# Another order of the head, the split weights and the column loads of a spectral-attention and expert kernel

### What is the reference?

```python
def attention(n):                                   # L0_attn_ref
    q, k, v = split(n @ w_qkv.T + b_qkv)            # into 16 heads
    qf, kf, vf = (fft(a)[:, :, :64] * freq for a, freq in (q, k, v))
    scores = sum(real(qf * conj(kf)), over features)       # one for each frequency
    attn = softmax(scores padded with zeros to 512)
    return real(fft_back(attn * vf)) @ w_out.T + b_out
def experts(n):                                     # L0_ffn_ref
    top_vals, top_idx = top_k(n @ router_w, 2)
    g = softmax(top_vals)
    return sum over the 2 experts e of g_e * ((silu(n @ w1[e]) * (n @ w3[e])) @ w2[e])
x = x + layernorm(attention(layernorm(x)))
x = x + layernorm(experts(layernorm(x)))
```

### What was edited?

- The head goes depth first: each of four rounds does the second and third normalisation, logits, top two and (groups 0 and 1) the routing of group g, beside the attention of group g + 1. VectorE now does the tail of `xn2` (3 of 8 tiles) in each round.
- The useless matmuls: 100 at the start stay; 6 stand ahead of the first scores, 6 ahead of the logits of each of the first three groups, and 16 behind the first two expert products; all others go.
- The split of `w13`: GpSimd rounds it in 8 pieces, and VectorE subtracts, in 8 pieces, what GpSimd subtracted in one.
- The columns of the experts' weights are loaded into TensorE's registers one for each tile, in place of 11 at the start of a turn.
- The last turn has 7 tiles, not 8, and `yo` 39 scatters, not 40. The inverted deviations of the first 16 output tiles are taken by ScalarE and VectorE after the last turn, not by a `pow` on GpSimd; their scaling follows there, where four of them were scaled in the last turn.
- The loads of `x` wait only for the first of them. ScalarE has one Sqrt at its start, and its Exp for the weights of the first 16 tiles stands in the third round.

```diff
+USED = 2 * BT[NB - 1] + E - 1
+END = STEP - (LT - USED)
+BY_ACT = 5
+SPLITS = 8
...
-WAIT_START, WAIT_RED, WAIT_ATTENTION, WAIT_OF, WAIT_Z, WAIT_COUNTS = 100, 16, 36, 20, 16, 34
-WAIT_LAST, WAIT_LOW = 16, 10
+WAIT_START, WAIT_STATS, WAIT_RED, WAIT_ATTENTION, WAIT_OF, WAIT_SUMS = 100, 0, 6, 0, 0, 0
+WAIT_LAST = 16
...
         def _(sp):
 
             for g in range(NG):
-                at_least(sp, s_x, 16 * g)
-                sp.dma_start(x[:, g * TG:(g + 1) * TG, :], x_dram[g]).then_inc(s_x, 16)
-            sp.dma_start(w13[:], w13_in).then_inc(s_we, 16)
+                if g == 1:
+                    sp.wait_ge(s_x[0], 16)
+                sp.dma_start(x[:, g * TG:(g + 1) * TG, :], x_dram[g]).then_inc(s_x[g], 16)
+            sp.dma_start(w13[:], w13_in).then_inc(s_w13, 16)
...
-            sp.wait_ge(s_yo, 16 * LT)
+            sp.wait_ge(s_yo, 16 * USED)
...
-            pool.wait_ge(s_we, 16 * N_EXP)
-            nc.gpsimd.tensor_copy(w13h[:], w13[:]).then_inc(s_w13, 1)
-            pool.wait_ge(s_w13, 1)
-            nc.gpsimd.tensor_tensor(w13l[:], w13[:], w13h[:].bitcast(F32), ALU.subtract).then_inc(s_w13, 1)
+            pool.wait_ge(s_w13, 16)
+            for c in range(SPLITS):
+                part = slice(c * E * 2 * F // SPLITS, (c + 1) * E * 2 * F // SPLITS)
+                nc.gpsimd.tensor_copy(w13h[:, part], w13[:, part]).then_inc(s_w13h, 1)
...
-            for j in range(LT):
-                if j == POW_AT:
-                    pool.wait_ge(s_var, 1)
-                    nc.gpsimd.tensor_tensor(rz[:, 0:EARLY_TILES], var[:], half[:], ALU.pow).then_inc(s_rz, 1)
+            for j in range(USED):
                 pool.wait_ge(s_ye, LAST * STEP + j + 1)
...
+            deviations1(group(1), 2)
+            spectrum(0)
+            exponents(0)
+            norm1(1, 0, TS)
+            of_out(0)
+            z_out(0)
+            deviations1(slice(2 * TG, NT), 3)
+            norm1(1, TS, TG)
+            for g in range(NG):
+                if g + 1 == NG:
+                    high(0, 0)
+                    high(1, 1)
+                deviations2(g)
+                if g + 1 < NG:
+                    spectrum(g + 1)
+                deviations3(g)
+                if g + 1 < NG:
+                    norm3(g, 0, BY_ACT)
+                    turned3_out(g, 0)
+                    exponents(g + 1)
+                    turned3_out(g, 1)
+                    of_out(g + 1)
+                    z_out(g + 1)
+                if g + 1 == NG - 1:
+                    act.wait_ge(s_gap, EARLY_TILES // TG)
+                    nc.scalar.activation(e2[:, 0:EARLY_TILES], gap[:, 0:EARLY_TILES], ACT.Exp, scale=-1.0).then_inc(s_e2, 1)
+                if g + 2 < NG:
+                    norm1(g + 2, 0, TG)
+            norm3(NG - 1, 0, TS)
+            silu(0, 0)
+            turned3_out(NG - 1, 0)
+            turned3_out(NG - 1, 1)
...
+            def stats2(m):
+
+                for t in range(TG):
+                    if t % TS == 0:
+                        hold(s_y, SEQS * m + t // TS + 1)
+                    V.bn_stats(st2[:, t, :], y[:, t // TS, t % TS * P:(t % TS + 1) * P]).then_inc(s_st2, 1)
+                dve.wait_ge(s_st2, TG * (m + 1))
+                moments(st2, mean2[:], dif2[:], m2_2[:], sq2[:], var2[:], s_half2, s_sq2, s_var2, m + 1)
+
+            def residuals(m):
+
+                for t in range(TG + 1):
+                    if t < TG:
+                        x1_of(m, t)
+                    if t > 0:
+                        x1_moments(m, t - 1)
+                dve.wait_ge(s_st3, TG * (m + 1))
+                moments(st3, mean3[:], dif3[:], m2_3[:], sq3[:], var3[:], s_half3, s_sq3, s_var3, m + 1)
+
+            def weights_low(c):
+
+                part = slice(c * E * 2 * F // SPLITS, (c + 1) * E * 2 * F // SPLITS)
+                dve.wait_ge(s_w13h, c + 1)
+                V.tensor_tensor(w13l[:, part], w13[:, part], w13h[:, part].bitcast(F32), ALU.subtract).then_inc(s_w13l, 1)
+
+            def norm3(b, first, end):
+
+                dve.wait_ge(s_nm3, b + 1)
+                for t in range(first, end):
+                    n = b * TG + t
+                    V.tensor_scalar(xn2[:, n, 0:D], x[:, n, :], r3[:, t:t + 1], nm3[:, t:t + 1], ALU.mult,
+                                    ALU.add).then_inc(s_xn2v, 1)
...
+            centre1(1, 2, 2)
+            centre1(2, NG, 3)
+            scales1(1, 2, 2)
+            filtered(0)
+            largest(0)
+            negated(0)
+            total(0)
+            inverted(0)
+            weighted(0)
+            spread(0)
             dve.wait_ge(s_back, 16)
             V.tensor_copy(tri[:], tri_f).then_inc(s_const, 1)
-            step(1, 0, None)
-            step(2, 1, 0)
-            step(3, 2, 1)
+            weights_low(0)
+            weights_low(1)
+            for g in range(NG):
+                stats2(g)
+                if g == 0:
+                    scales1(2, NG, 3)
+                elif g + 1 == NG:
+                    low(0, 0)
+                    low(1, 1)
+                if g + 1 < NG:
+                    weights_low(2 * g + 2)
+                scales2(g)
+                residuals(g)
+                if g + 1 < NG:
+                    weights_low(2 * g + 3)
+                inverted3(g)
+                shifts3(g)
+                if g + 1 < NG:
+                    filtered(g + 1)
+                    norm3(g, BY_ACT, TG)
+                    largest(g + 1)
+                    negated(g + 1)
+                    total(g + 1)
+                    inverted(g + 1)
+                    weighted(g + 1)
+                    spread(g + 1)
+                    top2(g)
+                    for r in range(NB - 1):
+                        if g + 1 == BATCHES[r][1]:
+                            route(r)
+            norm3(NG - 1, TS, TG)
+            piece(0)
...
             variances(0, 0, EARLY_TILES)
-            dve.wait_ge(s_sumz, 1)
-            V.tensor_scalar(var[:], varz[:, 0:EARLY_TILES], 1.0 / D, EPS, ALU.mult, ALU.add).then_inc(s_var, 1)
             with dve.Fori(ZTURNS[1], TURNS - 1) as turn:
                 turn_of(turn)
-            dve.wait_ge(s_rz, 1)
+            turn_of(TURNS - 1, last=True)
+
+            weights(slice(EARLY_TILES, NT), 2)
+            inverted_deviations(0, 0, EARLY_TILES)
             shifts(0, 0, EARLY_TILES)
-            dve.wait_ge(s_cz, 2)
-            turn_of(TURNS - 1, normed=0, last=True)
-
-            weights(slice(NT - TG, NT), 2)
-            for k in range(ZT, EARLY_TILES):
+            for k in range(EARLY_TILES):
                 added(k)
             sums_of(range(*PARTS[0]))
...
+            def turn3(b, q, bank_):
+                if b == NG - 1 and q == 1:
+                    pe.wait_ge(s_xn2v, by_vector(NG))
+                elif b == NG - 1:
+                    pe.wait_ge(s_xn2, by_act(NG))
+                else:
+                    pe.wait_ge(s_xn2, by_act(b) + (TS if q == 0 else BY_ACT))
+                    if q == 1:
+                        pe.wait_ge(s_xn2v, by_vector(b + 1))
+                for t in range(TS):
+                    ins = T.transpose(bank_[:, t * P:(t + 1) * P], xn2[:, b * TG + q * TS + t, 0:D], ident)
+                ins.then_inc(s_xn2p, 1)
...
-            cols = [pe.alloc_register(f"columns_{k}") for k in range(STEP + AHEAD)]
-
+            cols = [pe.alloc_register(f"columns_{k}") for k in range(STEP)]
+
+            def first_columns(n):
+
+                pe.load(cols[0:n], columns[0:1, 0:n])
+
+            def next_column(j, k):
+
+                pe.load(cols[k % STEP:k % STEP + 1], columns[0:1, bass.ds(j, 1)])
+
+            def column(k):
+                return pe.snap(cols[k % STEP], min_val=0, max_val=(E - 1) * 2 * F)
...
+            biases(0)
             transform(0, 0)
             transform(0, 1)
+            projections(0)
+            keep_busy(WAIT_RED, pb[1])
+            scores(0)
+            keep_busy(WAIT_ATTENTION, pb[5])
+            attention(0)
+            keep_busy(WAIT_OF, pb[5])
+            turned_of(0)
             pe.wait_ge(s_back, 16)
-            step(0, None, None)
-            pe.wait_ge(s_const, 5)
-            step(1, 0, None)
-            step(2, 1, 0)
-            step(3, 2, 1)
-            step(None, NG - 1, NG - 2)
+            spectra_out(0)
+            keep_busy(WAIT_OF, pb[5])
+            for g in range(NG):
+                tokens_out(g)
+                if g + 1 < NG:
+                    biases(g + 1)
+                    transform(g + 1, 0)
+                    transform(g + 1, 1)
+                    projections(g + 1)
+                    keep_busy(WAIT_STATS, pb[1])
+                    turn3(g, 0, turned3[0])
+                    scores(g + 1)
+                    turn3(g, 1, turned3[1])
+                    keep_busy(WAIT_RED, pb[3])
+                    at_least(pe, s_slots, 2 * sum(end <= g for _, end in BATCHES))
+                    at_least(pe, s_top, TOP * g)
```

(135 more changed lines are left out.)

229 lines of the change are left out of this document (48 added, 181 removed).

### What does the profiler show before the change?

The page is one execution under the profiler, slowest core; times in us unless marked ns, Lnnn a source line. Parts: engine busy times, 40 slices in busy tenths (PEclk is TensorE's granted clock), DMA queues, the critical chain, the costliest instruction groups (busy, mean ns, idle before and its releaser), DMA issues.

```text
span 291.1 us, 5846 instructions
## 1 busy us (share of the span) xinstructions
PE 221.0 (76%) x1710; PEld 194.7 (67%) x1711; DVE 172.7 (59%) x695; ACT 171.7 (59%) x517; POOL 153.9 (53%) x149
## 2 busy tenths in 40 slices
PE   8488949999978498898989899898989895800000
PEld 8467739797768387797979788797979794700000
DVE  1654594488988747743434446666757543450685
ACT  0625356495551456676767686676767672761763
POOL 7003930000777776277777777067777778771000
PEclk9899977999999789999999999999999998975555
DMA  7599930000111312544444469423333320115922
GB/s 261 149 361 341 435 169 3 0 3 0 47 54 48 117 49 86 152 132 122 127 127 126 118 128 156 127 72 90 90 90 90 85 87 33 50 54 144 308 73 72
DMA packets 42565, 34.78 MB, mean 119 GB/s; under 512 B 8369, under 2 KB 39089, under 8 KB 42290
## 3 DMA queue, kind: packets, MB, share of 16 engines
q1 hardware_dynamic: 37904, 24.20, 27.3%
q0 software_dynamic: 4352, 8.95, 10.2%
q10 hardware_dynamic: 290, 1.39, 1.2%
HBM read 16.64 MB, written 17.90 MB: 119 GB/s over the span
## 4 chain that ended last, share of the span: by engine, by line
PE 53%; DVE 22%; ACT 6%; issue 6%; POOL 6%; DMA 4%; SPq 0%; POOLq 0%; ACTq 0%; DVEq 0%
PE pair L1359 12%; PE pair L1337 7%; PE pair L1338 6%; PE pair L1339 6%; PE pair L1353 6%; POOL yo L550 5%; PE pair L1211 3%; PE pair L1248 3%; PE pair L1322 3%; DVE mean L749 2%; DMA x<-in_query 2%; DVE st L783 2%; ACT xn L570 2%; DMA yb<-yo 2%; DVE st L762 1%
## 5 line engine op out<-in xcount | busy, mean ns | idle before, releaser
L501 POOL DMA_INDIRECT xg<-xn,slots x64 | 61.9, 968 | 59.0 <-DVE slots L1028 33.7
L1359 PEld LDWEIGHTS pair<-w,hidt 128*128 128x128 f32 x352 | 53.3, 192 | 7.5 <-issue 0.2
L641 ACT ACTIVATE gate<-pair 128x256 f32<-128x256 f32 x88 | 34.1, 388 | 35.5 <-PE pair L1339 35.5
L1359 PE MATMUL pair<-w,hidt 128*128 x352 | 54.2, 277 | 0.0
L1337 PE MATMUL pair<-w13h,xh 128*128 x88 | 42.9, 487 | 14.7 <-DVE xl L927 10.9
L932 DVE TENSOR_TENSOR hid<-pair,gate 128x256 f32<-128x256 f32 x88 | 37.4, 425 | 26.2 <-ACT gate L641 24.4
L927 DVE TENSOR_TENSOR xl<-pair,xh 128x128 fp32r<-128x128 f32 x88 | 25.5, 291 | 33.4 <-ACT xh L637 33.2
L550 POOL DMA_INDIRECT yo<-fill,out_rows x40 | 38.6, 966 | 12.1 <-issue 10.9
L1211 PE MATMUL pair<-ones 128*128 128x128 bf16 x512 | 36.6, 236 | 1.1 <-DVE ones L730 1.1
L1211 PEld LDWEIGHTS pair<-ones 128*128 128x128 bf16 x512 | 34.3, 108 | 2.4 <-issue 1.0
L1339 PE MATMUL pair<-w13h,xl 128*128 x88 | 35.3, 401 | 0.0
(11 more groups left out here) (157 smaller groups left out, 364.6 us busy)
## 6 DMA issues: line engine op xcount, KB each, us to landing
xe<-xg SPq DMA_DIRECT2D x22, 256.0 KB
xg<-zero SPq DMA_DIRECT2D x6, 512.0 KB, 12.5
yg<-ye SPq DMA_DIRECT2D x12, 256.0 KB, 2.6
xg<-fill SPq DMA_DIRECT2D x1, 2600.0 KB, 19.6
x<-in_query SPq DMA_DIRECT2D x4, 512.0 KB, 3.8
w<-in_w SPq DMA_DIRECT2D x1, 2048.0 KB, 8.4
out_x<-x SPq DMA_DIRECT2D x7, 256.0 KB, 4.3
w<-in_w SPq DMA_DIRECT2D x1, 1024.0 KB, 11.3
```

What stands on the lines that cost most here:

```text
L501: pool.indirect_dma_start(out=xg[r], out_offset=bass.IndirectOffsetOnAxis(ap=slots[:, i, k:k + 1], axis=0), in_=xn2[:, k, 0:W if r == NB - ...
L641: nc.scalar.activation(gate[:, k % 2, :], pb[2 + k % 2][:, 0:F], ACT.Silu).then_inc(s_silu, 1)
L1359: ins = T.matmul(pb[6 + k % 2][:, 0:D], hidt[:, k % 2, c * P:(c + 1) * P], w2[:, bass.ds(col + c * D, D)], start=(c == 0), stop=(c == FC - 1))
```

### How long did it take before?

| | |
|---|---|
| median of three runs | 294.1 us (293.2 to 304.78) |
| the profiled execution | 293.34 us, its span in the trace 291.1 us |
| TensorE matmuls | 221.0 us busy (76%) |
| VectorE | 172.7 us busy (59%) |
| ScalarE | 171.7 us busy (59%) |
| GpSimd | 153.9 us busy (53%) |
| the useless matmuls, L1211 | x512, 36.6 us |
| the scatters to `yo`, L550 | x40, 38.6 us, 966 ns each, all on GpSimd |
| the first scatters, L501 | x64, 61.9 us, on GpSimd |

### What happened to the run time?

The edit cost 1.4% of the run time.

| | before | after |
|---|---|---|
| device time, four runs each, us | 293.2, 294.1 (and 304.13, 304.78) | 297.3, 297.6, 297.9, 297.94 |
| profiled execution and its span, us | 293.34, 291.1 | 297.3, 295.3 |
| mean granted clock of TensorE | 0.909 | 0.804 |

The ratio is 1.0138, with a 95% interval of 1.0104 to 1.0171: some 4 us slower, and clear of noise. The comparison leaves out the two long executions of before: on this chip the kernel before runs now near 294 and now near 305 us.

The account below looks back on a forecast made before the run. Bounds in turn: VectorE's chain in the head, TensorE's 1.46 us a tile in the expert part, GpSimd's scatters at the end. +5.5 + 0.5 - 2 - 4.4 = -0.4 us, leaned slightly slower to 295 us, range 284 to 306.

Parts of the forecast that it names:

- The head, "+5.5 us": Start to last logits: rounds of 24, 24 and 20 us, last logits near 113.5 us instead of 107.81, +5.5 us.
- The clock, "may add 0.5 us": In the head, a lower clock where TensorE now idles may add 0.5 us.
- The column loads, "2 us off": Expert part: eleven loads held TensorE 0.77 us a turn; later turns also wait for ScalarE; 2 us off for ten turns.
- The end, "-4.4 us": At GpSimd's scatters: it loses the `pow`, 2.95 us plus a gap, and one scatter, 0.97 + 0.30 us: -4.4 us.
- The rival named: Column loads hold TensorE 0.1 us or more a tile, rounds 2 us longer: 308 us; chance of over 2% slower 0.27.

### Why was the prediction wrong?

The changed kernel took 297.3 to 297.94 us against 293.2 and 294.1 us: 1.4% slower, with an interval of 1.0 to 1.7%. The prediction was 295 us, within the noise of no change; its sum was -0.4 us and the measured one +4.2 us.

The main cause of the measured outcome is the depth-first order of the head, in which each group's normalisation, logits and top two stand beside the attention of the next group, with no older group's work between. Call a round the time from one group's `y` product to the next one's: the three rounds took 73.4 us in the changed kernel and 53.7 us in a kernel with the old order and the rest of the new head. From the first `y` to the last residual VectorE waited 12.1 us for the softmax and the attention, against 1.2 us in the old order (18.9 against 8.2 us with its other waits). The depth-first order wins back 7.3 us by an earlier first `y` (27.0 against 34.3 us) and 1.4 us behind the last one. So over the whole head, up to the last logits, the 11 us between the two are 4.2 us of idle time on VectorE (41.6 against 37.4 us) and 6.8 us in which it was busy longer, 2.5 us of them for the `xn2` tiles that it took over. In all, the last logits came at 120.0 us in the changed kernel, at 109.0 us with the old order and the rest of the head new, and at 107.8 us before. With the depth-first order and TensorE kept busy again by useless matmuls they still came at 118.3 us. The chain through the last batch's scatters, the sixth turn's store, the gathers and the scatters to `yo` carries the delay on to the end.

- **The head, "+5.5 us": the right sign, half the size (+12.2 us).** The prediction counted the waits of a depth-first round one by one, and put the rounds at 24, 24 and 20 us and the last logits at 113.5 us (5.7 us above 107.81, not 5.5); measured were 24.4, 23.5 and 25.5 us. The failed step is the third round, put at 20 us. It does no routing, and the prediction gave it four microseconds less than the others. But in the other rounds VectorE's routing runs beside the way over `of`, `z` and `y` on TensorE. In the third VectorE has only the top two there, done at 100.0 us, and then waits 2.6 us for `y`: leaving the routing out made the wait visible and not the round shorter. In three more kernels with the depth-first order the third round took 22.9 to 23.7 us, never 20. From the last `y` to the logits the prediction counted 17.5 us; measured were 19.6. The first `y` was put at 28 us and came at 27.0. That the rounds lose more than they gain, and that the first `y` comes earlier, was right.
- **The clock, "may add 0.5 us": too small.** The granted clock was 0.64 from 51 to 75 us and 0.50 from 113 to 124 us, where before it was 1.00 in both. The 16 small matmuls of the logits took 3.32 us in the third round, where the last ones of before took 1.89 us. With useless matmuls put back where the chain has no work for TensorE, the three rounds took 72.9 us, nearly as long as without, and the last stretch was 1.7 us shorter; the last logits came 1.7 us earlier and the time fell from 297.75 to 295.28 us. So leaving the useless matmuls out is a second cause, worth 2.5 us of the time as tried here. The Trainium skill ("TensorE: Matmul & The Clock Gate", "HAM oscillation — how this bites in real kernels") describes a matmul kernel that falls back to the low clock in each of its waits. The trace of after agrees for its two longest waits in the rounds: TensorE waited 4.81 us up to 40.41 us and 5.79 us up to 89.41 us, and the granted clock, 1.00 from 30 to 35 and from 78 to 84 us, was 0.50 from 42 to 50 and from 90 to 100 us.
- **From the last logits to the slots, not in the sum: +2.0 us.** In the changed kernel the first tiles' products run at 1.2 GHz between the steps of the last top two, and VectorE, which takes turns with them, is held up. With useless matmuls put back off the chain the clock was 0.84 there, and this stretch, up to the first scatter, was 15.0 us, against 15.9 us after and 14.0 us before. So the clock seems to have a part in it, and the rest stays open.
- **The column loads, "2 us off": too small, and on which path it said rightly.** One load a tile in place of eleven a turn took 9.3 us off TensorE (135.0 to 125.7 us), but only 4.1 us off the time, since behind the sixth turn GpSimd sets the end. The prediction read 0.77 us at one turn, which would be 7.7 us for ten, and took off only 2 us, as later turns wait for ScalarE's loop as well. But with eleven loads TensorE paused 7.4 us in seven pieces between 140 and 240 us, and with one load a tile not at all.
- **The end, "-4.4 us": right.** From the gathers to the last scatter 4.3 us less, the `pow` with its gap and one scatter. This was not tried alone, but the eight traces agree on it, whatever their head and their loads: 72.2 to 72.6 us in the four with the old end, 68.1 to 68.2 us in the four with the new one.
- **The tail, not in the sum: -1.5 us.** Before, ScalarE loaded the table of Sqrt (1.28 us) behind the first late rows, on the chain. After, an earlier Sqrt had loaded it while ScalarE waited.
- **The rival named** was a column load that holds TensorE 0.1 us a tile, with rounds 2 us longer than counted, and 308 us. No such cost of the load shows: TensorE was busy for every microsecond from 140 to 240 us. The other half nearly came: the three rounds took 73.4 us where 68 were counted, 1.8 us a round.

That the forecast was not further off is partly luck. The head and the stretch behind it cost 8.2 us more than the sum had, and the column loads and the tail gave 3.7 us more.

### What carries over to other kernels?

A serial order is paid where nothing is left to fill a wait: before giving an engine's filler away, add up what stands between its last piece of work and the next, on all engines, and do it for the shortest round too, where a wait that a longer piece had hidden comes out. A gain on one engine counts only up to the point where the chain changes engines: here 9.3 us on TensorE were worth 4.1 us, about what GpSimd idled less ahead of the gathers (3.83 us, not 8.20), and the 7.94 us that it idled there before were the most that this stretch could give. Whether useless matmuls pay depends on the order around them: put them where the chain has no work for TensorE, and expect less from them where ScalarE takes over the chain once the clock is up. And compare a single round only with a second execution of the same code at hand: here the same third round took 25.5 and 23.7 us.

### What did the runs show of the hardware?

- Small VectorE instructions were held for microseconds beside GpSimd's work on SBUF: 4.97 us for one of 0.17 us in the kernel before, 3.68 and 7.87 us for two of 0.27 and 0.22 us in the same kernel without its useless matmuls. Which instructions were hit changed with small shifts of the two engines: in the latter GpSimd started its split 1.5 us later, and VectorE was 3.4 us later ahead of it. The Trainium skill ("SBUF — State Buffer", "Who interferes with whom") says that the two engines share a pair of ports which one of them locks for a whole instruction. The traces agree: each of the three ends within 0.1 us of a GpSimd instruction on the split of `w13`. Cut in eight, the rounding took 4.97 us in all, with the subtraction on VectorE, and no stall of microseconds is on the chain of after.
- Loading eleven registers from SBUF ahead of a product cost TensorE about 1 us a turn (9.3 us over some ten turns). One load between two products of each tile cost nothing that the trace shows.
- An indirect DMA of 128 rows took GpSimd 0.94 to 0.97 us as a rule, and 0.30 us until the next, the same for scatters and gathers. The last 56 of them before and the last 55 after, with no other pause than these 0.30 us and the `pow` of before, are what the end of these kernels is made of.
